# Expert slots in two rounds, with routing, shared expert and weight copies interleaved

### Which function is being tuned?

```python
x = x + _L1_attn_ref(_layernorm(x), ...)
x = x + _L1_ffn_ref(_layernorm(x), ...)

def _L1_ffn_ref(hidden_states, gate_w, shared_gate_w, ...):   # H = 128, I = 256, E = 32
    shared_out = silu(x @ shared_gate_w) * (x @ shared_up_w) @ shared_down_w
    logits = x @ gate_w
    topk_ids = argmax(logits); topk_val = max(logits)
    scores = sigmoid(topk_val)[:, None]
    # rows of x times score, sorted by expert
    g = ragged_dot(sorted_x, routed_gate_w, tokens_per_expert)
    u = ragged_dot(sorted_x, routed_up_w, tokens_per_expert)
    d = ragged_dot(silu(g) * u, routed_down_w, tokens_per_expert)
    return shared_out + d[inv]
```

### What was edited?

Slots are computed in two rounds. The first (`rank_a`, `slots_a`) takes the 12 tiles of batches 0 to 2 and runs at step 60 of the attention; batch 0 is scattered from step 61, batches 1 and 2 once the attention has ended. The second (`rank_b`, `slots_b`) gives the tokens of batch 3 the free rows of their expert's groups and new groups behind them; only batch 3 is scattered after it. The list of each group's expert is computed across partitions (`expert_list`) and turned into a row by a product with the identity, in place of two operations on one partition. The routing items of batches 0 to 2 are spread over steps 43 to 61, where they stood in steps 50 to 62. The shared expert, the routing of batch 3 and the first two sets of weight copies are interleaved in one list. The weight copies use other places, and the loads of the shared expert's weights are issued ahead of a chunk of expert weights.

```diff
-        places = copies(*((region_b, 4112 + n * EW) for n in range(2 * PER)), *((region_r, 2048 + n * EW) for n in range(PER)),
-                        (region_b, 0), (region_b, EW), (region_r, 0))
+        places = copies(*((region_r, 2048 + n * EW) for n in range(PER)), (region_b, 0), (region_b, EW),
+                        *((region_b, 4112 + n * EW) for n in range(2 * PER)), (region_r, 0))
...
-            late = {1: (("stat", 3),), 3: (("apply", 3),), 6: (("pre", 3),), 8: (("qk", 3),), 9: (("split", 3),), 13: (("load", 3),), 17: (("val", 3),), 50: (("rstat", 0),), 52: (("rapply", 0), ("rstat", 1)),
-                    53: (("rpre", 0),), 54: (("rapply", 1), ("rstat", 2)), 55: (("rpre", 1), ("route", 0)),
-                    57: (("rapply", 2), ("route", 1)), 58: (("rpre", 2), ("scale", 0)),
-                    60: (("route", 2), ("scale", 1)), 62: (("scale", 2),)}
+            late = {1: (("stat", 3),), 3: (("apply", 3),), 6: (("pre", 3),), 8: (("qk", 3),), 9: (("split", 3),), 13: (("load", 3),), 17: (("val", 3),),
+                    43: (("rstat", 0), ("rstat", 1)), 44: (("rapply", 0),), 45: (("rapply", 1),), 47: (("rpre", 0),), 48: (("rpre", 1),),
+                    50: (("rstat", 2),), 51: (("route", 0),), 52: (("rapply", 2),), 53: (("route", 1), ("scale", 0)),
+                    55: (("rpre", 2), ("scale", 1)), 57: (("route", 2),), 59: (("scale", 2),), 60: (("rank", 0),),
+                    61: (("scatter", 0),)}
...
             last = BATCH - 1
-            for step in (("end", last, 0), ("s_up", 0, 0), ("rstat", last, 0), ("rank", 0, 0), ("rapply", last, 0),
-                         ("rpre", last, 0), ("s_up", 0, 1), ("route", last, 0), ("s_down", 0, 0)):
-                yield step
-        SHARED_EARLY = IC
...
+                if what == "scatter":
+                    pool.wait_ge(M["zeroed"], 16)
+                    pool.wait_ge(M["slots"], 2 if b == BATCH - 1 else 1)
+                    pool.wait_ge(M["scaled"], b + 1)
+                    for t in range(b * NT, (b + 1) * NT):
+                        g.indirect_dma_start(out=xs_dram[:, :], out_offset=bass.IndirectOffsetOnAxis(ap=slot_i[:, t:t + 1], axis=0),
+                                             in_=rows_m[:, t, :], in_offset=None).then_inc(M["scattered"], 16)
...
-            pool.wait_ge(M["slots"], 1)
-            pool.wait_ge(M["scaled"], BATCH)
-            pool.wait_ge(M["zeroed"], 16)
-            for t in range(TILES):
-                g.indirect_dma_start(out=xs_dram[:, :], out_offset=bass.IndirectOffsetOnAxis(ap=slot_i[:, t:t + 1], axis=0),
-                                     in_=rows_m[:, t, :], in_offset=None).then_inc(M["scattered"], 16)
...
-                if what == "s_up":
+                if what == "silu":
                     silu(IC * b + i)
+                if what == "copies":
+                    if b == 0:
+                        a.wait_ge(M["slots"], 3)
+                        a.wait_ge(M["w_x"], 16 * 16)
...
+            tokens_sb(0)
+            tokens_sb(1)
             a.wait_ge(M["x4s"], BATCH)
...
+            def whole(dst):
+                link(d.tensor_scalar(dst, dst, ROUNDER, None, ALU.add))
+                link(d.tensor_scalar(dst, dst, -ROUNDER, None, ALU.add))
+            def per_tile(dst, cnt):
+                link(d.tensor_scalar(dst, cnt, (HALF - 1) / 2, 1.0 / HALF, ALU.add, ALU.mult))
+            def te(x):
+                return x.rearrange("p (t e) -> p t e", e=EXP)
+            def each(x, n):
+                return x.unsqueeze(1).to_broadcast([P, n, EXP])
+            def slots_a(at):
+                n = TILES - NT
+                per_tile(tiles_a, ps[:, at + BANK:at + BANK + EXP])
+                d.tensor_copy(m1[:, 0:n * EXP], ps[:, at:at + n * EXP]).then_inc(M["rank_read"], 1)
+                whole(tiles_a)
+                link(d.tensor_tensor_scan(incl_a, ones_f[:, :], tiles_a, 0.0, ALU.mult, ALU.add))
+                link(d.tensor_tensor(base_a, incl_a, tiles_a, ALU.subtract))
+                d.tensor_scalar(first_a, base_a, float(HALF), None, ALU.mult)
+                d.tensor_scalar(cap_a, tiles_a, float(HALF), None, ALU.mult)
+                link(d.tensor_scalar(past_a, incl_a, float(HALF), None, ALU.mult))
+                v.wait_ge(M["rank_read"], 1)
+                link(d.tensor_tensor(te(m1[:, 0:n * EXP]), te(m1[:, 0:n * EXP]), each(first_a, n), ALU.add))
+                link(d.tensor_tensor(te(m2[:, 0:n * EXP]), te(m1[:, 0:n * EXP]), hot[:, 0:n, :], ALU.mult))
+                link(d.tensor_reduce(slot_f[:, 0:n], te(m2[:, 0:n * EXP]), AX.X, ALU.add))
+                d.tensor_copy(slot_i[:, 0:n], slot_f[:, 0:n]).then_inc(M["slots"], 1)
+                d.tensor_scalar(over_a, incl_a[:, EXP - 1:EXP], row_of, float(EXP), ALU.is_le, ALU.mult)
+                d.tensor_tensor(row_in_b, row_of, incl_a[:, EXP - 1:EXP], ALU.subtract)
+                link(d.tensor_scalar(at_most_a, incl_a, row_of, None, ALU.is_le))
+                link(d.tensor_reduce(count_a, at_most_a, AX.X, ALU.add))
+                link(d.tensor_tensor(count_a, count_a, over_a, ALU.subtract))
+            def slots_b(at):
+                n, t0 = NT, TILES - NT
+                rank_b, over, part = te(ps[:, at:at + n * EXP]), te(m1[:, 0:n * EXP]), te(m2[:, 0:n * EXP])
+                per_tile(tiles_b, ps[:, at + BANK:at + BANK + EXP])
+                whole(tiles_b)
+                link(d.tensor_tensor(more_b, tiles_b, tiles_a, ALU.subtract))
+                link(d.tensor_tensor_scan(incl_b, ones_f[:, :], more_b, 0.0, ALU.mult, ALU.add))
+                link(d.scalar_tensor_tensor(out=base_b, in0=incl_b, scalar=incl_a[:, EXP - 1:EXP], in1=more_b, op0=ALU.add,
+                                            op1=ALU.subtract))
+                d.scalar_tensor_tensor(out=shift_b, in0=base_b, scalar=float(HALF), in1=past_a, op0=ALU.mult, op1=ALU.subtract)
+                link(d.tensor_tensor(over, rank_b, each(cap_a, n), ALU.is_ge))
+                d.tensor_tensor(part, rank_b, each(first_a, n), ALU.add).then_inc(M["rank_read"], 1)
+                v.wait_ge(M["rank_read"], 2)
+                link(d.tensor_tensor(over, over, each(shift_b, n), ALU.mult))
+                link(d.tensor_tensor(part, part, over, ALU.add))
+                link(d.tensor_tensor(part, part, hot[:, t0:TILES, :], ALU.mult))
+                link(d.tensor_reduce(slot_f[:, t0:TILES], part, AX.X, ALU.add))
+                d.tensor_copy(slot_i[:, t0:TILES], slot_f[:, t0:TILES]).then_inc(M["slots"], 1)
+            def expert_list():
+                link(d.tensor_scalar(at_most_b, incl_b, row_in_b, None, ALU.is_le))
+                link(d.tensor_reduce(count_b, at_most_b, AX.X, ALU.add))
+                d.tensor_tensor(count_b, count_b, count_a, ALU.add).then_inc(M["counted"], 1)
...
-                if what == "s_up":
+                if what == "gate":
                     gate_s(IC * b + i)
-                if what == "s_down":
+                if what == "add":
                     add_s(b)
+                if what == "rank":
+                    v.wait_ge(M["ranked"], b + 1)
+                    (slots_b if b else slots_a)(l1_bank[what, b, i] * BANK)
+                if what == "experts":
+                    expert_list()
+                if what == "copies":
+                    if b == 0:
+                        v.wait_ge(M["slots"], 3)
+                        v.wait_ge(M["w_x"], 16 * 16)
+                    weights_one(b, [expert_of(b, w) for w in (1, 2)])
+                if what == "row":
+                    v.wait_ge(M["row_mm"], 1)
+                    at = l1_bank[what, b, i] * BANK
+                    d.tensor_scalar(exp_of, ps[0:1, at:at + PER * PAIRS], float(EXP - 1), None, ALU.min).then_inc(M["slots"], 1)
...
-            v.wait_ge(M["rank_mm"], 1)
-            cnt = bank(1)[:, 0:EXP]
-            link(d.tensor_scalar(ntile, cnt, (HALF - 1) / 2, 1.0 / HALF, ALU.add, ALU.mult))
-            link(d.tensor_scalar(ntile, ntile, ROUNDER, None, ALU.add))
-            link(d.tensor_scalar(ntile, ntile, -ROUNDER, None, ALU.add))
-            link(d.tensor_tensor_scan(incl, ones_f[:, :], ntile, 0.0, ALU.mult, ALU.add))
...
-            link(d.scalar_tensor_tensor(out=te(m1), in0=base_e.unsqueeze(1).to_broadcast([P, TILES, EXP]), scalar=float(HALF),
-                                        in1=te(bank(7)), op0=ALU.mult, op1=ALU.add))
-            link(d.tensor_tensor(te(m2), te(m1), hot, ALU.mult))
-            link(d.tensor_reduce(slot_f, te(m2), AX.X, ALU.add))
-            d.tensor_copy(slot_i, slot_f).then_inc(M["slots"], 1)
-            scale_rows(BATCH - 1)
-            for n in range(SHARED_EARLY, SHARED_EARLY + IC):
-                gate_s(n)
-            add_s(SHARED_EARLY // IC)
-            nst = PER * PAIRS
-            m3v = m3.rearrange("p (j e) -> p j e", e=EXP)
-            link(d.tensor_tensor(m3v, consts[0:1, EXP:EXP + nst].unsqueeze(2).to_broadcast([1, nst, EXP]),
```

(141 more changed lines are left out.)

10 lines of the change are left out of this document (removed).

### Where does the old version spend its time?

One profiled execution on the slowest core, in us unless ns is written; L12 is line 12 of the kernel. 1 busy time (PEld: TensorE's weight loads), 2 busy tenths in 40 slices (PEclk: granted clock), 3 DMA queues, 4 the chain that ended last, 5 costly groups with the idle time before them and its releaser, 6 DMA issues. The chain is left out here.

```text
span 696.4 us, 14320 instructions
## 1 busy us (share of the span) xinstructions
PE 591.4 (85%) x5356; PEld 345.8 (50%) x5357; DVE 519.2 (75%) x912; ACT 360.7 (52%) x566; POOL 308.8 (44%) x247
## 2 busy tenths in 40 slices
PE   3768687999999999999999887878999888756995
PEld 3245455666767667666676563522232234442442
DVE  5777888989788888897889556588678736663883
ACT  0322243467575775765747642315756577303883
POOL 2775636564546464546457412413200010072686
PEclk9778999999999999999999999968999999978998
DMA  8312001010101010100011080606683261014341
GB/s 253 86 37 94 17 17 24 17 32 10 32 17 25 17 25 16 32 23 19 18 24 31 8 192 1 136 8 140 227 213 105 91 213 48 0 39 110 52 65 16
DMA packets 33297, 44.03 MB, mean 63 GB/s; under 512 B 9248, under 2 KB 24652, under 8 KB 32460
## 3 DMA queue, kind: packets, MB, share of 16 engines
q1 hardware_dynamic: 29260, 40.99, 22.2%
q0 software_dynamic: 3968, 2.12, 2.3%
HBM read 27.54 MB, written 8.41 MB: 52 GB/s over the span
## 5 line engine op out<-in xcount | busy, mean ns | idle before, releaser
L618 POOL TENSOR_TENSOR rnorm<-ssum_c,neg_half 128x16 f32<-128x16 f32 x32 | 94.3, 2946 | 108.2 <-DVE ssum_c L1011 106.7
L630 POOL TENSOR_TENSOR region_r<-region_b,region_w 128x512 f32<-128x512 f32 x64 | 82.8, 1314 | 38.7 <-DVE region_b L1016 38.1
L1171 DVE TENSOR_REDUCE mneg<-ps 128x2 f32<-128x1024 f32 x64 | 77.1, 1219 | 22.4 <-PE ps L1611 21.4
L838 ACT ACTIVATE region_r<-ps 128x1024 f32<-128x1024 f32 x64 | 63.0, 1023 | 34.2 <-PE ps L1627 34.1
L740 ACT ACTIVATE region_w<-ps 128x1024 f32<-128x1024 f32 x32 | 32.8, 1025 | 63.7 <-PE ps L1396 63.7
L594 POOL TENSOR_TENSOR var_eps<-mv,eps 128x4 f32<-128x4 f32 x20 | 8.0, 401 | 126.0 <-DVE mv L953 126.0
L1395 PE MATMUL ps<-region_w,hT 128*128 128x512 f32 x64 | 37.7, 673 | 19.9 <-DVE region_b L1016 19.0
L725 ACT ACT_TABLE_LOAD x39 | 50.0, 1283 | 1.4 <-PEq L1874 0.7
L1016 DVE TENSOR_TENSOR region_b<-ps,rnorm 128x1024 f32<-128x1024 f32 x32 | 39.1, 1221 | 11.8 <-POOL rnorm L618 11.0
L712 POOL DMA_INDIRECT out<-region_r x24 | 38.3, 1594 | 21.2 <-DVE region_r L1324 14.0
L1509 PE MATMUL ps<-region_w 128*114 128x512 f32 x96 | 46.5, 607 | 0.6 <-ACT region_w L757 0.6
(11 more groups left out here) (245 smaller groups left out, 1425.8 us busy)
## 6 DMA issues: line engine op xcount, KB each, us to landing
region_w<-in_wx SPq DMA_DIRECT2D x16, 768.0 KB, 4.2
region_b<-region_w SPq DMA_DIRECT2D x56, 130.0 KB, 2.3
parts_dram<-region_b SPq DMA_DIRECT2D x6, 384.0 KB, 2.6
xs_dram<-region_w SPq DMA_DIRECT2D x1, 1548.0 KB, 7.0
region_w<-in_wqkv SPq DMA_DIRECT2D x2, 768.0 KB, 9.3
pts<-xs_dram SPq DMA_DIRECT2D x24, 64.0 KB, 2.0
region_w<-parts_dram SPq DMA_DIRECT2D x3, 384.0 KB, 6.8
region_b<-parts_dram SPq DMA_DIRECT2D x3, 384.0 KB, 7.4
```

Source lines behind the costliest of these rows:

```text
L618: g.tensor_tensor(rnorm[:, :], ssum_c[n % 2][:, :], neg_half[:, :], ALU.pow).then_inc(S["rnormed"], 1)
L630: g.tensor_tensor(dst, src, tab, ALU.mult).then_inc(S["rot_bb"], 1)
L838: act_(dst, bank(l1_bank[what, b, i], of=2), ACT.Exp).then_inc(T["ex"], 1)
L1171: d.tensor_reduce(mneg[b % 2][:, 2 * i:2 * i + 2], bank(l1_bank[what, b, i], of=2) .rearrange("p (q t) -> p q t", q=2), AX.X, ALU.max, neg ...
```

### How fast was the old version?

| what | value |
|---|---|
| time before, median of 3 runs | 699.26 us (696.89 to 703.05) |
| time of the profiled execution | 698.23 us |
| span of the profile | 696.4 us |
| TensorE busy | 591.4 us (85%) |
| VectorE busy | 519.2 us (75%) |
| ScalarE busy | 360.7 us (52%) |
| GpSimd busy | 308.8 us (44%) |
| DMA, mean | 63 GB/s |

### Faster or slower?

Change in run time: -2.7%.

The changed kernel took 682.08 us (median of 4 runs, 679.96 to 687.53) beside 701.15 us (median of 4) for the kernel before: a ratio of 0.9732, 95% interval 0.969 to 0.9774. The profiled execution has a span of 678.1 us against 696.4, so 18.3 us are there to be found in the two traces. Busy time hardly moved: TensorE 591.4 to 587.9 us, VectorE 519.2 to 517.0, ScalarE 360.7 to 360.5, GpSimd 308.8 to 306.5. The kernel does the same work in less waiting.

What follows compares the result with a forecast made beforehand. The shared expert was taken to limit the stretch between attention and routed experts, at 28 to 30 us. Saving 16 us and giving back 1 in the attention, 699.3 - 16 + 1 gave about 684 us, 677 to 692 in 8 of 10 cases.

Steps and rivals of the forecast that it cites:

- Rows sooner by scattering three quarters of them early: Between attention and routed experts: four scatters behind the last routing, slots ready near 610 us, rows loaded near 617, not 634.81.
- The shared expert limits what is left: After the attention, from near 590 us: about 24 us of PE products, 28 to 30 us in all, last sum near 623.
- the two copy sets: Beside the shared expert: two sets of weight copies move ahead of its last sum, costing some 5 us of VectorE.
- the first product of the routed stage: Start of the routed experts: expected near 627 us against 643.11, 16 us saved, the stage itself unchanged.
- The clock: Shared expert before the change: PE busy 6.47 of 10 us at granted clock 0.66; products counted at full clock, 1.99 and 2.05 us.
- The give-back in the attention: Attention's last steps: first slot calculation, about 4 us of VectorE, and rank products give back about 1 us.
- PE is full there: Attention's last steps: PE, not VectorE, was taken to be full, with about 1 us given back.
- The two operations on one partition: Between attention and routed experts: two single-partition operations of 3.34 us leave VectorE.
- The strongest way to slower: Attention's steps: early routing items stall in-order queues, half a dozen 2 us stalls, tail saving only 5 us; about 706 us.

### Why was the prediction right?

Forecast were 684 us, in a range of 677 to 692, and a clear gain; measured were 682.08 us and a ratio of 0.9732 (0.969 to 0.9774). Not every term was right in size, and the net effect in the attention had the wrong sign.

**The main cause.** Two chains ran side by side between the end of the attention and the routed experts: slots, sixteen scatters and the load of sorted rows on one side, the shared expert and then the weight copies on the other. Before, they ended close together: rows loaded at 634.81 us, the last shared sum started at 634.61 us. The change shortened both, to 615.25 and 619.66 us, and VectorE's first gated product of the routed stage moved from 643.11 to 624.36 us, 18.75 of the 18.3 us net (behind it 0.4 us were given back). TensorE's three largest waits between the attention and the first gated product fell from 16.2 to 4.1 us in all. That both halves were needed was shown by undoing one at a time: with the scatters alone late again the kernel took 696.97 us, with the shared expert alone back in turns (and the copies behind it) 695.18 us. Each half by itself is worth only 0.7 to 0.8% (ratios of 0.9932 and 0.9923), together they are worth 2.7%.

The chain of the shared expert was the longer one before. Behind its last sum stood 8.50 us of copies and register loads; from the load of the rows to the gated product it took 5.28 us where nothing else held it up (the run with late scatters). An estimate from these two is that rows were ready some 3 us earlier than needed.

**Rows sooner by scattering three quarters of them early.** Forecast: slots of the last batch ready near 610 us and rows loaded near 617. Measured: the last four scatters begin at 609.16 us and the load is issued at 615.25. Right. From the first scatter on the chain to the load it was 24.0 us (sixteen scatters) and is 6.1 us (four). The forecast took 1.4 us for each scatter; they are issued every 1.27 us, and the average before was raised by a single one of 3.37 us.

**The shared expert limits what is left, at 28 to 30 us of PE from 590 us on.** Forecast: last sum near 623 us, with the weight copies in the same stretch. Measured: 619.66 us, 3.3 us sooner. The bound was the right one (PE busy 27.3 of the 33.0 us between 591.4 and 624.4, before 33.7 of 51.4) and 590 plus 28 to 30 us fits; the term that was too large is the one for the two copy sets. It stood at some 5 us of VectorE on the path. Measured are 2.1 us of copies and 1.2 us of waiting for their register loads, and they fell mostly into idle time of VectorE: with the copies alone put behind the sum again, the last sum came only 1.1 us sooner. Behind the sum they saved 2.9 us (4.70 us to the first gated product in place of 7.56), so by the traces the early copies brought 1.7 us net, a small part of the whole.

What the forecast called the first product of the routed stage, at 643.11 us, is VectorE's gated product; TensorE's first product there started at 638.30 us, and starts at 620.30 us now. The forecast compared the same operation before and after, so the sum does not suffer from it.

**The clock.** The prediction quoted the granted clock of 0.66 and counted only products at full clock. Before, two of the four down products took 3.50 and 3.78 us where 2.07 is usual, at a granted clock of 0.83 and 0.66; after, one took 2.80 us and the others 2.0, at 0.90 or more. An estimate from these durations is that 2.4 us of the gain are the clock's (1.4 and 1.7 us over the usual before, 0.7 us after). The denser stream goes with it: before, PE had waited 2.44 and 5.40 us right ahead of the two slow products. One such wait does not decide: with the shared expert in turns but without the operations on one partition PE waited 2.53 us ahead of a down product that took 2.05 us at a granted clock of 1.00. With the scatters late, PE waited 11.82 us for rows, the granted clock fell to 0.50, and the first five groups of products of the routed stage took 1.06 us instead of 0.59, where the changed kernel has one such group; the stage from its first product on was still only 0.4 us longer (58.2 against 57.8 us). The Trainium skill (TensorE: Matmul & The Clock Gate, "Part 1: The HAM clock gate") says that the array falls to 1.2 GHz when it has been idle and is released by activity; the 0.50 after 11.82 us of waiting agrees.

**The give-back in the attention had the wrong sign.** Forecast: the slots of the first twelve tiles, about 4 us of VectorE, and the rank products cost 1 us, as PE is full there. Measured from step 32, which is identical in both: the last exponential starts after 50.1 us instead of 51.8 us, 1.7 us sooner with the additional work in it. The step that failed is "PE is full there": the window of 570 to 580 us had PE at 7.16 of 10 us in the profile before, and its waits list 2.8 us in which PE stood at two transposes for a layernorm by VectorE that was issued only a step or two ahead. Spreading the routing items removed these waits, and the forecast had no term for that. With the items alone put back to their old steps the waits returned (2.8 us, two times), the attention's last exponential started 2.6 us later, and the kernel took 687.15 us (the intervals of the ratios overlap, so the account rests on the traces). The cost itself was sized about right: that run has the additional work at the old steps, and its last exponential comes 0.9 us later than in the kernel before. So 0.9 us were given up and 2.6 us won back.

**The two operations on one partition.** Forecast: they leave VectorE. They did: 3.34 us each before, replaced by three operations of 0.23, 0.19 and 0.16 us on 128 partitions, one product with the identity and a row operation of 0.25 us. Their price on the path was not forecast by itself. With the shared expert in turns but without them, the turn in which both had stood took 8.94 us instead of 12.62 us: 3.7 us, of which 1.7 us are a down product that no longer ran slow (2.05 us instead of 3.78). The Trainium skill (VectorE: DVE Perf Modes, section on the TRN2 errata) gives the duration of an f32 addition of two tensors as its elements plus 151, at 0.96 GHz. For the comparison of 3072 elements on one partition that is an estimate of 3.36 us; the trace has 3.34.

**The fear that did not come true.** The strongest way to slower was a routing item that stalls all in-order queues, priced at about 706 us for the whole. Stalls of PE of this kind were there in the kernel before (the two waits of 2.8 us in all), and the change removed them.

### What carries over to other kernels?

Where two chains meet in front of a stage, look up when each of them ends and what still stands behind it: if they end close together, shortening one brings little (here under 1% each way, about 5 of 18.8 us), and a trial of either part alone hides what both are worth. Work whose inputs are complete for three quarters of the data can be started for these, with a small correcting round behind the last quarter; here the chain from the first scatter behind the last slots to the load went from 24.0 to 6.1 us. When an item is placed into a list that all engines walk in order, keep its producer several steps ahead of its consumer: a distance of one or two steps cost 2.8 us here on an engine that was taken to be full. When the start of a stage is compared between kernels, compare it at more than one engine: here the stage seemed 2.1 us longer by VectorE's first operation and 0.4 us by TensorE's.

### What did the runs show of the hardware?

In these traces the granted clock fell where TensorE had idled. In the run with late scatters PE was busy 2.85 of 10 us, the granted clock stood at 0.62 and then 0.50, and the first twenty products of the next stage took 1.06 us instead of 0.59. In the kernel before, a down product behind a wait of 5.40 us took 3.78 us instead of 2.07.

An indirect scatter of 128 rows occupies GpSimd 0.96 us and is issued every 1.27 us (the first of a series took 1.19 us, and one in the kernel before 3.37 us, for a reason that is open); from the issue of the last one (631.72 us) to the load that waits for it (634.01 us) it was 2.3 us.

A register load on VectorE's queue took 0.30 to 0.94 us in the changed kernel (48 of them, median 0.31 us). A copy of 128x768 f32 between two such loads took about 0.55 us, so fetching the number of the expert can cost more than copying its weights.
